# A decoder's quantized feed-forward: weight quantization moved to the context projection, peaks of x per sequence, rounding on ScalarE, four banks for the output sums

**Profiler page.** The page is one execution under the profiler, slowest core; times in us unless marked ns, Lnnn a source line. Parts: engine busy times, 40 slices in busy tenths (PEclk is TensorE's granted clock), DMA queues, the critical chain, the costliest instruction groups (busy, mean ns, idle before and its releaser), DMA issues. The chain is left out here.

```text
span 4079.0 us, 55583 instructions
## 1 busy us (share of the span) xinstructions
PE 3365.5 (83%) x19386; PEld 1793.7 (44%) x19386; DVE 2331.9 (57%) x3831; ACT 1766.4 (43%) x3261; POOL 440.3 (11%) x477
## 2 busy tenths in 40 slices
PE   6989994695999999999999762999916899999453
PEld 3766662372333333333333261666613666666211
DVE  6433332454777788787877320444456566653686
ACT  4544442420676676666766610222212433442232
POOL 0011121002010100101001117000060000000001
PEclk8999996896999999999999965999957999999675
DMA  7534323755454454645454043111142111110100
GB/s 221 123 80 90 82 59 127 258 170 92 50 69 66 74 73 69 88 61 75 57 59 59 17 178 129 45 46 46 42 141 92 43 43 43 50 58 11 52 26 36
DMA packets 277740, 326.24 MB, mean 80 GB/s; under 512 B 82552, under 2 KB 231424, under 8 KB 275186
## 3 DMA queue, kind: packets, MB, share of 16 engines
q1 hardware_dynamic: 262258, 275.67, 30.6%
q0 software_dynamic: 15232, 47.20, 4.1%
HBM read 220.84 MB, written 100.66 MB: 79 GB/s over the span
## 5 line engine op out<-in xcount | busy, mean ns | idle before, releaser
L1267 DVE TENSOR_REDUCE xa_half_max<-xa_pA 128x1 f32<-128x801 f32 (+1 forms) x1024 | 973.5, 986 | 260.6 <-PE xa_pA L1156 215.9
L1245 ACT ACTIVATE xa_probs<-xa_pB 128x512 f32<-128x512 f32 (+1 forms) x1664 | 887.8, 600 | 412.0 <-PE xa_pB L1166 409.0
L1156 PE MATMUL xa_pA<-xa_kx,xa_qx 96*128 96x512 bf16 (+2 forms) x2048 | 539.6, 346 | 67.4 <-DVE xa_half_max L1267 38.1
L1166 PE MATMUL xa_pB<-xa_qx,xa_kx 99*128 99x512 bf16 (+1 forms) x1664 | 558.4, 382 | 4.8 <-ACT xa_probs L1245 4.8
L1180 PE MATMUL xa_pO<-xa_probs,xa_v 128*32 128x512 f32 (+1 forms) x3328 | 443.9, 604 | 4.4
L1156 PEld LDWEIGHTS xa_pA<-xa_kx,xa_qx 96*128 96x128 bf16 x2048 | 150.2, 98 | 583.0 <-DVE xa_half_max L1267 417.4
L1166 PEld LDWEIGHTS xa_pB<-xa_qx,xa_kx 99*128 99x128 bf16 (+1 forms) x1664 | 164.5, 100 | 229.5 <-ACT xa_probs L1245 102.4
L770 DVE TENSOR_REDUCE wa_negmax<-wa_pA 128x4 f32<-128x768 f32 x128 | 122.3, 957 | 245.9 <-PE wa_pA L608 243.1
L1600 PE MATMUL et_p<-ek_w,et_xT 128*128 x568 | 258.4, 598 | 1.3 <-ACT et_xT L1638 1.1
L2027 PE MATMUL mx_pS<-mx_cn,mx_pT 128*128 128x256 f32 (+1 forms) x832 | 194.5, 392 | 13.8 <-ACT mx_probs L2149 13.8
L2007 PE MATMUL mx_pS<-mx_cT,mx_qk 128*128 128x512 f32 (+1 forms) x512 | 183.2, 510 | 7.0 <-ACT mx_qk L2096 7.0
(11 more groups left out here) (318 smaller groups left out, 4953.6 us busy)
## 6 DMA issues: line engine op xcount, KB each, us to landing
xa_kx<-kx_parts SPq DMA_DIRECT2D x192, 200.1 KB, 7.8
kx_parts<-pc_parts SPq DMA_DIRECT2D x64, 303.0 KB, 3.1
wa_kq<-k_parts SPq DMA_DIRECT2D x192, 72.0 KB
mx_cT<-in_cT SPq DMA_DIRECT2D x8, 1601.0 KB
vx<-pc_vs SPq DMA_DIRECT2D x50, 256.0 KB
wa_qq<-q_parts SPq DMA_DIRECT2D x192, 64.0 KB
xa_qx<-qx_parts SPq DMA_DIRECT2D x192, 64.0 KB, 8.2
xa_v_raw<-vx SPq DMA_DIRECT2D x32, 384.0 KB
```

Of the source, the lines that this page charges most:

```text
L1156: mm = pe.matmul(pA[h][:, at - lo:at - lo + w], qx[0:SPLIT, hg, j, qt * P:(qt + 1) * P], kx[0:SPLIT, hg, j, at:at + w], start=True, stop=True)
L1166: pe.matmul(bank(what)[0:m, :], kx[0:ROWS_B, hg, j, kt * P:kt * P + m], qx[0:ROWS_B, hg, j, :], start=True, stop=True).then_inc(scored, 1)
L1245: act.activation(probs[0:m, slot_of(u, kt, j), :], bank(("second", u, kt, j))[0:m, :], ACT.Exp).then_inc(exped, 1)
L1267: dve.tensor_reduce(half_max[:, tile, h:h + 1], pA[h][:, 0:HALF[h + 1] - HALF[h]], AX.X, ALU.max, negate=True).then_inc(half_maxed, 1)
```

**Old kernel.**

| what | value |
|---|---|
| median of 3 runs | 4073.56 us (4073.13 to 4073.82) |
| the profiled execution: time, span | 4081.39 us, 4079.0 us |
| whole span, busy: PE, VectorE, ScalarE | 83%, 57%, 43% |
| value half of the context projection | 849 to 938 us |
| weight stage | 3804.8 to 3844.7 us |
| up stage | 3845.7 to 3937.6 us; 20 us from 3880: VectorE busy 18.41, PE 14.20, granted clock 0.83 |
| down stage | 3938.4 to 4079 us; 40 us from 3960: VectorE busy 31.77, PE 12.95, granted clock 0.50 |

**Computes.**

```python
def _act_fake_quant(x, clip_factor):        # one scale for the whole tensor
    scale = sigmoid(clip_factor) * max(abs(x)) / 127
    return clip(round(x / scale), -128, 127) * scale
def _weight_fake_quant(w):                  # one scale for each row
    scale = max(abs(w), axis=1, keepdims=True) / 127
    return clip(round(w / scale), -128, 127) * scale
xq  = _act_fake_quant(x, clip_x)
hid = silu(xq @ Wq(w_gate).T) * (xq @ Wq(w_up).T)      # 704 wide
y   = _act_fake_quant(hid, clip_down) @ Wq(w_down).T
out = layernorm(x + y)
```

**Patch.** The weights are quantized inside the value half of the context projection: three sections (gate, up, down) whose maxima, scaling, clipping, rounding, transposes and copies stand between the pairs of value tiles; the turned weights go to DRAM and are loaded at the head of the up stage. The memory phase takes the maximum of each sequence's x. Rounding (multiply and add the constant; subtract it) is done by ScalarE, and VectorE only clips between the two. The up stage takes one maximum for each sequence, over 128 x 3072 elements. The down stage works in halves of three tiles (128x1536), its sums go to four banks of two token tiles each, and ScalarE normalizes. All loops of these two stages are written out. The old weight stage and the shared tail's use here are removed.

```diff
+        raw = mem.sb("raw", [P, 2, IT * D])
+        qw = mem.sb("qw", [P, 2, IT * D], BF16)
...
+        SECTIONS = 3
+        MEASURE_AT, CLIP_AT, TURN_AT = (2, 14, 26), (6, 18, 30), (10, 22, 34)
+        ROW_AT = 38
...
+        def turn_weights(pe, s):
+            pe.wait_ge(w_rounded, s + 1)
+            after(pe, w_copied, 2 * s)
+            bank = [acc[k][:, :].bitcast(BF16) for k in range(2)]
+            if s < 2:
+                for c in range(KC):
+                    for it in range(IT):
+                        m = width(it)
+                        mm = pe.transpose(bank[c][:, it * P:it * P + m], rounded_of(s)[0:m, it, c * P:(c + 1) * P],
+                                          g.identb[0:m, 0:m])
+                    mm.then_inc(w_turned, 1)
...
+            for s, n in enumerate(("gate", "up")):
+                w = d["L1_ffn_w_" + n]
+                sp.dma_start(raw_of(s)[:, 0:IT - 1, :], w[0:full, :].rearrange("(t p) n -> p t n", p=P)).then_inc(raw_loaded, 16)
+                sp.dma_start(raw_of(s)[0:ILAST, IT - 1, :], w[full:INNER, :]).then_inc(raw_loaded, 16)
...
+                if n == TURN_AT[0]:
+                    sp.wait_ge(w_rounded, 1)
+                    sp.dma_start(raw_of(2), d["L1_ffn_w_down"].rearrange("(c p) n -> p c n", p=P)).then_inc(raw_loaded, 16)
+                for s in range(2):
+                    if n == TURN_AT[s] + 4:
+                        sp.wait_ge(w_copied, 2 * s + 2)
+                        sp.dma_start(wgu_out[:, s, :, :], turned[:, s, 0:KC * INNER].rearrange("p (c n) -> p c n", c=KC))\
+                          .then_inc(w_stored, 16)
...
+                if n in TURN_AT:
+                    turn_weights(pe, TURN_AT.index(n))
+                if n == ROW_AT:
+                    pe.wait_ge(diag_ready, KC)
+                    for c in range(KC):
+                        mm = pe.matmul(acc[2][:, c * P:(c + 1) * P], ones[:, :], diag[:, c, :], start=True, stop=True)
+                    mm.then_inc(row_summed, 1)
...
+            def shift_weights(s):
+                act.wait_ge(w_measured, s + 1)
+                for i in range(parts_of(s)):
+                    k = column(s, i)
+                    act.activation(raw_of(s)[:, i, :], raw_of(s)[:, i, :], ACT.Identity, bias=round_up[:, :],
+                                   scale=inv[:, k:k + 1]).then_inc(w_shifted, 1)
+            def round_weights(s):
+                act.wait_ge(w_clipped, s + 1)
+                after(act, w_turned, 2 * (s - 1))
+                act.activation(rounded_of(s), raw_of(s), ACT.Identity, bias=round_off[:, :]).then_inc(w_rounded, 1)
+            def copy_weights(s):
+                if s == 2:
+                    act.wait_ge(w_stored, 16)
+                for k in range(2):
+                    act.wait_ge(w_turned, 2 * s + k + 1)
+                    from_bank = acc[k][:, :].bitcast(BF16)
+                    if s < 2:
+                        act.activation(turned[:, s, k * INNER:(k + 1) * INNER], from_bank[:, 0:INNER], ACT.Copy).then_inc(w_copied, 1)
...
+            for s in range(SECTIONS):
+                shift_weights(s)
+                round_weights(s)
+                copy_weights(s)
+            act.wait_ge(row_summed, 1)
+            act.activation(row[:, :], acc[2][:, 0:D], ACT.Copy).then_inc(row_copied, 1)
+            act.wait_ge(clip_loaded, 32)
+            act.activation(g.sig[:, :], clip[:, :], ACT.Sigmoid).then_inc(sig_ready, 1)
 
...
+            def measure(s):
+                cols = slice(column(s, 0), column(s, 0) + parts_of(s))
+                dve.wait_ge(raw_loaded, 16 * sum(LOADS[0:s + 1]))
+                link(dve.tensor_reduce(scale[:, cols], raw_of(s), AX.X, ALU.max, apply_absolute_value=True))
+                if s < 2:
+                    link(dve.memset(scale[ILAST:P, column(s, IT - 1):column(s, IT)], 1.0))
+                link(dve.tensor_scalar(scale[:, cols], scale[:, cols], 1 / QMAX, None, ALU.mult))
+                link(dve.reciprocal(inv[:, cols], scale[:, cols]))
+                dve.sem_inc(w_measured, 1)
...
+            def clip_weights(s):
+                dve.wait_ge(w_shifted, sum(parts_of(k) for k in range(s + 1)))
+                dve.tensor_scalar(raw_of(s), raw_of(s), ROUND + QMAX, ROUND - QMAX - 1, ALU.min, ALU.max).then_inc(w_clipped, 1)
...
+            def peak(b):
+                if not 0 <= b < B:
+                    return
+                dve.wait_ge(normal[2], (b + 1) * QT)
+                dve.tensor_reduce(g.xpeak[:, b:b + 1], g.x[:, b * QT:(b + 1) * QT, :].rearrange("p t n -> p (t n)"), AX.X,
+                                  ALU.max, apply_absolute_value=True).then_inc(peaked, 1)
...
+                peak(b - 2)
...
+            peak(B - 2)
+            peak(B - 1)
...
+                load_x(0)
+                for s in range(2):
+                    sp.dma_start(wgu[:, s, :, :], wgu_in[:, s, :, :]).then_inc(gu_loaded[s], 16)
+                load_x(1)
+                sp.dma_start(wd[:, 0:IT - 1, :], wd_in[:, 0:IT - 1, :]).then_inc(wd_loaded, 16)
+                sp.dma_start(wd[0:ILAST, IT - 1, :], wd_in[0:ILAST, IT - 1, :]).then_inc(wd_loaded, 16)
+                sp.dma_start(down_row[:, :], row_in.to_broadcast([P, D])).then_inc(row_loaded, 16)
+                for b in range(2, B):
+                    load_x(b)
...
+                def shift_x(b):
+                    act.wait_ge(x_loaded[b % 2], b // 2 * 16 + 16)
+                    after(act, xq_ready, b)
+                    act.activation(xs[:, :, :], xT[:, b % 2, :, :], ACT.Identity, bias=round_up[:, :], scale=inv_x[:, :])\
+                       .then_inc(x_shifted, 1)
+                def round_x(b):
+                    act.wait_ge(x_clipped, b + 1)
+                    after(act, up_done, (b - 1) * IT)
+                    act.activation(xq[:, b % 2, :, :], xs[:, :, :], ACT.Identity, bias=round_off[:, :]).then_inc(xq_ready, 1)
+                act.wait_ge(inv_ready, 1)
+                shift_x(0)
+                round_x(0)
+                for b in range(B):
+                    for it in range(IT):
+                        n, m = b * IT + it, width(it)
+                        act.wait_ge(gate_done, n + 1)
+                        after(act, hid_ready, n - 1)
+                        act.activation(sg[0:m, it % 2, :], pg[it % 2][0:m, :], ACT.Silu, scale=col[0:m, it:it + 1])\
+                           .then_inc(silu_ready, 1)
+                        if it == 1 and b + 1 < B:
+                            shift_x(b + 1)
+                        if it == 3 and b + 1 < B:
+                            round_x(b + 1)
...
+                def clip_x(b):
+                    dve.wait_ge(x_shifted, b + 1)
+                    dve.tensor_scalar(xs[:, :, :], xs[:, :, :], ROUND + QMAX, ROUND - QMAX - 1, ALU.min, ALU.max)\
+                       .then_inc(x_clipped, 1)
+                dve.tensor_reduce(xmax[:, :], g.xpeak[:, :], AX.X, ALU.max).then_inc(x_peak, 1)
...
+                clip_x(0)
+                dve.wait_ge(blank, 1)
+                for b in range(B):
+                    for it in range(IT):
+                        n, m = b * IT + it, width(it)
+                        dve.wait_ge(up_done, n + 1)
+                        dve.wait_ge(silu_ready, n + 1)
+                        dve.scalar_tensor_tensor(out=hid[0:m, it, b * S:(b + 1) * S], in0=pu[it % 2][0:m, :],
+                                                 scalar=col[0:m, IT + it:IT + it + 1], in1=sg[0:m, it % 2, :],
+                                                 op0=ALU.mult, op1=ALU.mult).then_inc(hid_ready, 1)
+                        if it == 2 and b + 1 < B:
+                            clip_x(b + 1)
+                    dve.wait_ge(hid_ready, (b + 1) * IT)
+                    dve.tensor_reduce(peak[:, :, b], hid[:, :, b * S:(b + 1) * S], AX.X, ALU.max,
+                                      apply_absolute_value=True).then_inc(peaked, 1)
+                dve.wait_ge(peaked, B)
...
+            def third(i):
+                return slice(i * HALF, (i + 1) * HALF)
...
+                        after(pe, bank_free, n - BANKS + 1)
+                        for i in range(2):
+                            t = 2 * k + i
+                            for it in range(IT):
+                                m = P if it < IT - 1 else ILAST
+                                mm = pe.matmul(bank[n % BANKS][:, i, :], hq[0:m, b % 2, it, t * P:(t + 1) * P], wd[0:m, it, :],
+                                               start=(it == 0), stop=(it == IT - 1))
+                        mm.then_inc(summed, 1)
...
+                def shift_h(b, i):
+                    after(act, hq_ready, (b - 1) * 2 + i + 1)
+                    act.activation(hs[:, third(i), :], hid[:, third(i), b * S:(b + 1) * S], ACT.Identity,
+                                   bias=round_up[:, :], scale=inv_h[:, :]).then_inc(h_shifted, 1)
+                def round_h(b, i):
```

(136 more changed lines are left out.)

327 lines of the change are left out of this document (136 added, 191 removed).

**Outcome.** Change in run time: -1.7%.

| | before | after |
|---|---|---|
| median (4 runs each) | 4073.69 us (4073.13 to 4075.61) | 4005.44 us (4004.07 to 4006.97) |
| ratio, 95% interval | 1 | 0.9832 (0.9815 to 0.9849) |
| profiled execution: time, span | 4081.39 us, 4079.0 us | 4004.07 us, 4002.4 us |

A forecast was written before the change was run, and what follows sets the result against it. VectorE was taken to set the order in the last 275 us. Head -39, up stage -11, down stage -35, projection +5 and +2, peaks +1 sum to -77 us: 3996 us, range 3978 to 4018.

The forecast's parts named there:

- a cost of 1 us: Memory phase: taking each sequence's peaks of x there was put at 1 us more.
- The weight stage, forecast -39: Head of the feed-forward, to the first rounded x: 7 to 8 us where 46.6 stood, so 39 us fall away.
- The up stage, forecast -11: Up stage, period 10.25 us: VectorE's six products, one clip and one maximum make about 9, saving some 11 over eight sequences.
- The down stage, forecast -35: Down stage, period 16.08 us: about 11 us after the change; eight periods save 38 us, less some 3.
- the loop: Down stage: rounding, sums, addition, shift, normalization, with shifts only after the next sequence's first pair of sums; about 11 us.
- a longer start: Down stage: some 3 us taken off the 38 us that eight periods save.
- the projection +7 us: Context projection: about 5 us for transposes and a matmul pair, plus 1 to 2 for weight loads in the key half.
- the transposes in a full TensorE: Projection, TensorE busy 87.93 of 89 us: 36 transposes and a matmul pair cost their own time, about 5 us with turnarounds.
- the weight loads: Key half of the context projection: loading the weights there may cost 1 to 2 us.
- The feared stalls of TensorE's in-order queue: Projection: TensorE's in-order wait for rounded weights stalls it at three points; part of the slower case, stalls over 45 us.
- The other side: Projection stalls over 45 us and last two stages' ScalarE loops serializing to old periods: about 4085 us; slower given 0.02.

**Why the prediction was right, and where its steps missed.**

The forecast was 3996 us (-77), in a range of 3978 to 4018; measured were 4005.44 us (-68.3).

**Main cause.** The kernel got faster because two stretches paced by VectorE's work and its waits were cut: the weight stage of the feed-forward, 46.6 us from its barrier to the first rounded x, became 15.5 us (-31.1), and the down stage fell from 140.6 to 103.2 us (-37.4). All else together, +9.1 in the projection, -4.5 in the memory phase and -2.9 in the up stage, comes to +1.7 us. That the total lies 9 us from the forecast is in part luck: the weight stage and the up stage missed by 8 us each, and 5.5 us of that came back in the memory phase, where a cost of 1 us was forecast.

**The weight stage, forecast -39, measured -31.1.** The forecast listed what is left, a small maximum, the all-partition maximum, four scalar steps, the load of x and three passes, and gave them 7 to 8 us. The step that failed is the price of the all-partition maximum: its run of 0.38 us was counted, its start was not. In the kernel before it came right behind VectorE's maximum over all of x, 8.69 us long, and a start beneath those 8.69 us could not be seen. With that maximum gone, GpSimd began 8.1 us after its input was there (6.9 to 7.3 us in five further kernels with the same head). When one more such operation was run at the end of the memory phase, the wait fell to 0.1 us and the first rounded x came 7.5 us after the barrier, as forecast. The Trainium skill, "GPSIMD Engine Reference", section 2.1 Instruction dispatch, states that the first call of a freshly loaded GpSimd kernel pays a code load of about 6 us that no instruction of the profile shows; the 5.56 us ahead of the extra operation agree with it, and the 6.9 to 8.1 us at the head of the feed-forward are longer. That the time goes into a code load no run here shows. A second cost was not in the forecast either: ScalarE's first pass waited for 12 columns of scales that VectorE finished in 3.02 us beside GpSimd's fill of zeros, against 0.23 us in the kernel before, so up to 2.8 us of the 15.5 are this (an estimate; no kernel with the fill elsewhere was run). In the kernel with the extra operation the same 3.02 us lay mostly beneath the load of x, which landed 3.9 us after its issue.

**The up stage, forecast -11, measured -2.9.** The forecast added up VectorE's work (six products, a clip, one maximum of 3.35 us: 9 us) and took it for the period; with 9 us the saving over eight sequences is 10, not 11 us. The step that failed is to put VectorE's waits at nothing. Its work was no larger than forecast (40.96 us busy in five sequences, 8.2 us each), but the period was 9.5 to 10.2 us: in the 3.35 us of the one maximum VectorE frees neither of the two banks of up products, TensorE waits for it up to 3.0 us and ScalarE up to 2.0 us, and then VectorE waits for them. With the maximum taken after each product again, 0.7 us at a time, VectorE had 8.6 us of work in a sequence, the period was 8.74 us and the stage together with its head 11.7 us shorter. Part of that goes with the granted clock: with the one maximum two sequences took 9.5 us at 1.00 and most others 10.1 to 10.2 us at 0.83, and with the maxima spread the clock stayed at 1.00 over five sequences; at the same clock the gain is 0.8 us a period. Joining the maxima thus gave away more than the stage gained.

**The down stage, forecast -35, measured -37.4.** The forecast named the loop: rounding, sums, addition, shifts, and the normalization that ScalarE reaches only then, about 11 us. At 11 us its eight periods would save 41 us rather than the 38 that it wrote. The period was 11.53 us with a wait of 3.12 us of ScalarE for the shifts. The 3 us that it took off for a longer start did not come: GpSimd's first root came 19.6 us after the stage's first instruction, against 20.8 before, and the time from the first root to the last fell by 35.7 us. With the shifts computed ahead of the first addition the period fell to 9.3 to 9.6 us, which shows that this loop bounds the changed stage. What the forecast did not separate is where the gain comes from. One bank in place of four left the period at 11.53 us. The multiplication back on VectorE left it at 11.63 us. With the normalization back too, the period was 12.86 us, still 3.2 below the old one, though VectorE then had 11.9 us of work in it against 12.3 before. So of the 37.4 us, 26.1 (140.6 to 114.5) stayed with both passes on VectorE: in that kernel, with passes of 1536 elements, pairs of tiles and a written-out order, VectorE stands idle 1 us in a sequence where it was idle 3.8. The other 11.3 us came from handing both passes to ScalarE. The results also leave by SyncE's queue, from two buffers in turn, and no longer by GpSimd's. Which of these, width, pairing, order or stores, removed how much of the idle time was not tried.

**Projection and memory phase.** The forecast gave the projection +7 us, 5 of them for the transposes in a full TensorE; the value half grew by 3.7 us (12 transposes took 1.09 us), the key half (to the first value tile), with the weight loads in it, by 4.3 us in this trace where 1 to 2 were forecast (3.2 to 8.4 in the six experiments), the way to cross attention by 1.1. The feared stalls of TensorE's in-order queue did not come: it was busy 90.68 of 93 us. The memory phase was put at +1 us for the peaks and was 4.5 us shorter (3.8 to 4.5 in the experiments). The same 2656 matmuls kept TensorE busy 650.5 us there in place of 655.5, at a mean granted clock of 0.95 in place of 0.94; eight of them took 5.10 us at 0.72 in place of 6.74 at 0.55. Why the clock was lower before is open, as there is one trace without the peaks.

**The other side.** The forecast named one way to a slower kernel: stalls over 45 us in the projection, and loops of ScalarE and VectorE as long as the old periods. The stalls did not come. The loops came near it in the up stage (9.5 to 10.2 us against 10.25) and not in the down stage (11.53 against 16.08).

**What to carry to other kernels.**

When work is taken away, look for what ran beneath it: the 8.69 us maximum could hide the start of another engine's operation, 6.9 to 8.1 us where it stands bare. Where one engine frees the buffers of others, a joined reduction can cost more than several short ones, even where it is less work in sum: here one of 3.35 us against six of 0.69 us. And an in-order engine that takes over passes needs their inputs computed as early as they can be, not where the old order left them: moving one small instruction (0.16 us) ahead of the first addition took 2 us off each of the periods of 11.53 us.

**What the hardware showed that was not expected.**

- A VectorE instruction of 12 columns (one operand a scalar of each partition) took 3.02 us while GpSimd filled 64x4096 zeros and ended 0.02 us after it; a like instruction of 12 columns took 0.23 us in the kernel before, with no fill beside it. The 128x1 steps just ahead of it took 0.15 to 0.16 us during the same fill. The Trainium skill, "SBUF — State Buffer", section "SBUF: two separate sides", states that VectorE and GpSimd share a pair of ports under an exclusive lock: where a VectorE instruction runs in a two-port mode, it or GpSimd's, whichever starts first, gets the pair for its whole length and the other blocks. The 3.02 us agree with this if the 12 columns ran in such a mode and the small steps did not, which no run here shows.
- GpSimd's root of four columns took 1.58 to 1.62 us when VectorE's clip of 1536 elements (0.96 us) ran at its start, and 1.01 us in the last two sequences without one; next to the 1.81 us multiplication it took 1.01 us too.
- That multiplication by a scalar of each partition took 1.81 us for 128x1536, read as three rows of a wider tile, where the clip of the same size took 0.96 us and a multiplication with a maximum, 128x512 out of the same wide tile, in the kernel before 0.48 us (three of them 1.44 us).
